# First batch's LayerNorm tiles divided among three engines, and the weights' preparation moved behind them

### What does this kernel compute?

```python
x = L0_attn_query                                  # (8, 1024, 512), float32
x = x + attention(layernorm(x), in_proj, out_proj) # causal, 16 heads of 32
x = x + ffn(layernorm(x), wf, uf, wi, ui, wc, uc, wo, uo, ...)

def layernorm(x, eps=1e-05):
    m = jnp.mean(x, axis=-1, keepdims=True)
    v = jnp.var(x, axis=-1, keepdims=True)
    return (x - m) / jnp.sqrt(v + eps)

def ffn(x, ...):          # a recurrence over the 8 sequences
    ft = sigmoid(xt @ wf.T + c @ uf.T + bf)
    it = sigmoid(xt @ wi.T + c @ ui.T + bi)
    gt = tanh(xt @ wc.T + c @ uc.T + bc)
    c = ft * c + it * gt
    ...
    return tanh(x @ wo.T + c_final @ uo.T + bo)
```

### Which lines change?

`first_center` on VectorE subtracts the mean and scales in one operation for tiles 2 to 7; ScalarE keeps both operations for tiles 0 and 1 and only converts the others to float16. GpSimd makes the low parts of tiles 2, 3, 4 and 6, VectorE those of 0, 1, 5 and 7. The steps of weights 1 and 2 stand behind the last tile, the transposes of tiles 0 and 1 ahead of the second half's moments, and eight filling matmuls (`keep_busy`) are gone.

```diff
+FIRST_BY_SCALAR, FIRST_LOWS = 2, ((0, 1, 5, 7), (2, 3, 4, 6))
...
     add("weight_low", 0)
-    first_split(0, 4)
-    add("first_low", 0)
-    add("first_low", 1)
+    for t in range(TT // 2):
+        add("first_center", t)
+        add("first_high", t)
+    for t in range(TT // 2):
+        add("first_low", t)
     add("token_stats", 0, 3)
-    add("first_low", 2)
-    add("first_low", 3)
+    first_turns(0, 2)
     add("first_moments", 1)
-    first_turns(0, 4)
+    first_turns(2, 4)
+    for t in range(TT // 2, TT):
+        add("first_center", t)
+        if t + 1 < TT:
+            add("first_high", t)
+    for t in range(TT // 2, TT - 1):
+        add("first_low", t)
+    keys(0, 0)
+    add("first_high", TT - 1)
+    first_turns(4, 6)
+    add("keys_low", 0, 0)
+    add("first_low", TT - 1)
+    first_turns(6, 8)
+    add("fill_ones", 0)
     add("weight_tops", 1)
-    first_split(4, 6)
-    keys(0, 0)
-    add("first_low", 4)
+    keys(0, 1)
     add("weight_turn", 1)
     add("weight_scale", 1)
-    first_split(6, 8)
-    for t in (5, 6, 7):
-        add("first_low", t)
-    add("keys_low", 0, 0)
-    add("keep_busy", 8)
-    first_turns(4, 8)
     add("weight_high", 1)
-    add("fill_ones", 0)
     add("weight_tops", 2)
-    keys(0, 1)
+    add("keys_low", 0, 1)
+    keys(1, 0)
     add("weight_turn", 2)
     add("weight_scale", 2)
-    add("keys_low", 0, 1)
     add("weight_low", 1)
     add("weight_high", 2)
     add("weight_low", 2)
     add("masks")
     add("shift_rows", 2)
-    keys(1, 0)
     keys(1, 1)
     add("queries", 0)
...
             def first_high_(t):      # ScalarE
-                act.wait_ge(first_centered, t + 1)
...
+                if t < FIRST_BY_SCALAR:
...
+                act.wait_ge(first_normed, t - FIRST_BY_SCALAR + 1)
+                nc.scalar.activation(first_parts[:, t, 0], xs_first[:, t], ACT.Copy).then_inc(first_high, 1)
...
+            def first_low_(t):       # GpSimd
+                if t not in FIRST_LOWS[1]:
+                    return
+                pool.wait_ge(first_high, t + 1)
+                nc.gpsimd.tensor_tensor(first_parts[:, t, 1], xs_first[:, t], first_parts[:, t, 0], ALU.subtract
+                                        ).then_inc(first_low[1], 1)
...
+            def first_center(t):     # VectorE
+                if t < FIRST_BY_SCALAR:
+                    return
+                dve.wait_ge(moments_done, t // (TT // 2) + 1)
+                nc.vector.tensor_scalar(xs_first[:, t], xs_first[:, t], token_moments[:, 0, t:t + 1],
+                                        token_moments[:, 1, t:t + 1], ALU.subtract, ALU.mult).then_inc(first_normed, 1)
```

More of the change, by code:

```diff
@@ L166, in second_tiles @@
                 make_tile(t)
[L168 to L172, removed]
     def first_turns(first, last):
@@ L572, in build @@
         tile_normed, tile_high, tile_low, tile_copied = sem("tile_normed"), sem("tile_high"), sem("tile_low"), slots("tile_copied")
-        first_centered, first_high, first_low, first_turned = sem("first_centered"), sem("first_high"), slots("first_low"), slots("first_turned")
+        first_centered, first_normed, first_high = sem("first_centered"), sem("first_normed"), sem("first_high")
+        first_low, first_turned = slots("first_low"), slots("first_turned")
         xs_loaded, stats_done, var_done, eps_added = slots("xs_loaded"), sem("stats_done"), sem("var_done"), sem("eps_added")
@@ L916, in first_turn @@
                 pe.wait_ge(made, MADE_FIRST)
-                pe.wait_ge(first_low[t % 2], t // 2 + 1)
+                by = int(t in FIRST_LOWS[1])
+                pe.wait_ge(first_low[by], FIRST_LOWS[by].index(t) + 1)
                 turn_parts(use, lambda l, e: first_parts[:, t, l, e * P:(e + 1) * P])
@@ L1183, in first_center @@
             def first_center(t):
-                act.wait_ge(moments_done, t // (TT // 2) + 1)
+                if t >= FIRST_BY_SCALAR:
+                    return
+                act.wait_ge(moments_done, 1)
                 nc.scalar.activation(xs_first[:, t], xs_first[:, t], ACT.Identity, bias=minus_mean[:, t:t + 1]
@@ L1188, in first_high_ @@
             def first_high_(t):
-                act.wait_ge(first_centered, t + 1)
-                nc.scalar.activation(first_parts[:, t, 0], xs_first[:, t], ACT.Copy, scale=token_moments[:, 1, t:t + 1]
-                                     ).then_inc(first_high, 1)
+                if t < FIRST_BY_SCALAR:
+                    act.wait_ge(first_centered, t + 1)
+                    nc.scalar.activation(first_parts[:, t, 0], xs_first[:, t], ACT.Copy, scale=token_moments[:, 1, t:t + 1]
+                                         ).then_inc(first_high, 1)
+                    return
+                act.wait_ge(first_normed, t - FIRST_BY_SCALAR + 1)
+                nc.scalar.activation(first_parts[:, t, 0], xs_first[:, t], ACT.Copy).then_inc(first_high, 1)
             def first_copy(t):
@@ L1429, in first_moments @@
                 pool.wait_ge(made, MADE_FIRST)
-                nc.gpsimd.tensor_scalar(minus_mean[:, some], token_moments[:, 0, some], -1.0, None, ALU.mult
-                                        ).then_inc(eps_added, 1)
+                if half == 0:
+                    nc.gpsimd.tensor_scalar(minus_mean[:, 0:FIRST_BY_SCALAR], token_moments[:, 0, 0:FIRST_BY_SCALAR], -1.0, None,
+                                            ALU.mult).then_inc(eps_added, 1)
                 nc.gpsimd.tensor_tensor(var_eps[:, some], token_moments[:, 1, some], eps[:, some], ALU.add).then_inc(eps_added, 1)
-                pool.wait_ge(eps_added, 2 * (half + 1))
+                pool.wait_ge(eps_added, half + 2)
                 nc.gpsimd.tensor_tensor(token_moments[:, 1, some], var_eps[:, some], power[:, some], ALU.pow).then_inc(moments_done, 1)
+            def first_low_(t):
+                if t not in FIRST_LOWS[1]:
+                    return
+                pool.wait_ge(first_high, t + 1)
+                nc.gpsimd.tensor_tensor(first_parts[:, t, 1], xs_first[:, t], first_parts[:, t, 0], ALU.subtract
+                                        ).then_inc(first_low[1], 1)
             def weight_low(i):
@@ L1445, in tile_moments_ @@
                 nc.gpsimd.tensor_tensor(var_eps[:, some], tile_moments[:, 1, some], eps[:, some], ALU.add).then_inc(eps_added, 1)
-                pool.wait_ge(eps_added, half + 5)
+                pool.wait_ge(eps_added, half + 4)
                 nc.gpsimd.tensor_tensor(tile_moments[:, 1, some], var_eps[:, some], power[:, some], ALU.pow).then_inc(moments_done, 1)
@@ L1457, in token_moments_ @@
                 nc.gpsimd.tensor_tensor(var_eps[:, :], token_moments[:, 1], eps[:, :], ALU.add).then_inc(eps_added, 1)
-                pool.wait_ge(eps_added, b + 5)
+                pool.wait_ge(eps_added, b + 4)
                 nc.gpsimd.tensor_tensor(token_moments[:, 1], var_eps[:, :], power[:, :], ALU.pow).then_inc(moments_done, 1)
@@ L1495, in residual @@
                 nc.gpsimd.tensor_tensor(x1_all[:, b], x1_all[:, b], zx[b], ALU.add).then_inc(out_done[0], 1)
-            run({"constants": constants, "first_moments": first_moments, "tile_moments": tile_moments_, "tile_low": tile_low_,
+            run({"constants": constants, "first_moments": first_moments, "first_low": first_low_, "tile_moments": tile_moments_, "tile_low": tile_low_,
                  "fill_probabilities": fill_probabilities, "fill_ones": fill_ones, "weight_low": weight_low,
@@ L1559, in tile_copy @@
                                           ).then_inc(tile_copied[1], 1)
+            def first_center(t):
+                if t < FIRST_BY_SCALAR:
+                    return
+                dve.wait_ge(moments_done, t // (TT // 2) + 1)
+                nc.vector.tensor_scalar(xs_first[:, t], xs_first[:, t], token_moments[:, 0, t:t + 1],
+                                        token_moments[:, 1, t:t + 1], ALU.subtract, ALU.mult).then_inc(first_normed, 1)
             def first_low_(t):
+                if t not in FIRST_LOWS[0]:
+                    return
                 dve.wait_ge(first_high, t + 1)
-                nc.vector.scalar_tensor_tensor(first_parts[:, t, 1], xs_first[:, t], token_moments[:, 1, t:t + 1],
-                                               first_parts[:, t, 0], ALU.mult, ALU.subtract).then_inc(first_low[t % 2], 1)
+                if t < FIRST_BY_SCALAR:
+                    low = nc.vector.scalar_tensor_tensor(first_parts[:, t, 1], xs_first[:, t], token_moments[:, 1, t:t + 1],
+                                                         first_parts[:, t, 0], ALU.mult, ALU.subtract)
+                else:
+                    low = nc.vector.tensor_tensor(first_parts[:, t, 1], xs_first[:, t], first_parts[:, t, 0], ALU.subtract)
+                low.then_inc(first_low[0], 1)
             def first_copy(t):
@@ L1797, in residual @@
                 nc.vector.tensor_tensor(x1_all[:, b], x1_all[:, b], zx[b], ALU.add).then_inc(out_done[1], 1)
```

(2 more changed lines are left out.)

### What did one profiled run look like?

How to read it: one execution, slowest core, us unless ns; L and a number is a source line. 1 busy time by engine, 2 the same in 40 slices (tenths; PEclk the granted TensorE clock), 3 DMA queues, 4 the chain that set the end, 5 groups by cost and what they waited for, 6 DMA issues and landing times.

```text
span 782.4 us, 21434 instructions; the slowest of 8 cores (774.5 to 782.4 us)
## 1 busy us (share of the span) xinstructions
PE 731.1 (93%) x8391; PEld 467.6 (60%) x8391; DVE 525.2 (67%) x1245; ACT 466.9 (60%) x955; POOL 383.8 (49%) x385
## 2 busy tenths in 40 slices
PE   7999897789999999999999999999989899999992
PEld 3455564454555556555555555565555589999991
DVE  5888757957877887787688768665654318533445
ACT  3737655555766676787677768866665644322223
POOL 6156557737765774777487568633332424000003
PEclk9999999999999999999999999999999999999997
DMA  8634666475666559577856656445963410400002
GB/s 248 210 82 140 180 159 173 106 226 150 192 197 183 163 164 247 156 195 205 243 142 217 173 167 198 136 109 162 273 196 89 135 74 15 137 3 2 3 3 107
DMA packets 74179, 116.58 MB, mean 149 GB/s; under 512 B 25824, under 2 KB 37088, under 8 KB 72160
## 3 DMA queue, kind: packets, MB, share of 16 engines
q1 hardware_dynamic: 66592, 106.95, 47.0%
q10 hardware_dynamic: 7488, 8.27, 4.2%
HBM read 72.13 MB, written 14.73 MB: 111 GB/s over the span
## 4 chain that ended last, share of the span: by engine, by line
PE 72%; DVE 9%; ACT 5%; DMA 5%; issue 4%; ACTq 1%; SPq 1%; POOLq 1%; POOL 1%; DVEq 0%
PE ps L883 55%; PE ps L1059 6%; PE ps L1039 4%; PE ps L1010 3%; DMA piece<-in_w_ff 2%; PE ps L1004 2%; ACTq L1291 1%; PE ps L894 1%; DVE stats L1528 1%; DMA v<-x_dram 1%; DVE xt L1619 1%; DMA v<-in_w_att 1%; PE ps L1041 1%; DMA xs<-in_x_nat 1%; SPq L743 1%
## 5 line engine op out<-in xcount | busy, mean ns | idle before, releaser
L1476 POOL TENSOR_TENSOR pt<-p,pt 128x512 f16<-128x512 f32 (+7 forms) x256 | 206.4, 813 | 223.0 <-ACT p L1273 222.3
L883 PE MATMUL ps<-xn,w_in 128*128 128x512 f16 (+1 forms) x1152 | 209.9, 327 | 1.1 <-DVE xn L1558 0.5
L883 PE MATMUL ps<-w_in,xn 128*128 128x512 f16 x768 | 184.7, 378 | 0.0
L1270 ACT ACTIVATE pt<-ps,exp_scale 128x512 f16<-128x512 f32 (+7 forms) x256 | 128.6, 502 | 40.4 <-PE ps L1041 35.4
L883 PEld LDWEIGHTS ps<-xn,w_in 128*128 128x128 f16 x1152 | 88.7, 98 | 77.7 <-issue 14.4
L1273 ACT ACTIVATE p<-ps,exp_scale 128x512 f32<-128x512 f32 (+7 forms) x256 | 129.7, 507 | 1.7 <-POOL pt L1476 1.7
L1059 PEld LDWEIGHTS ps<-v,pt 128*128 128x128 f16 x2048 | 93.7, 98 | 49.0 <-issue 6.7
L1660 DVE CUSTOM_DVE_ANT_0 unmaxed<-ps,mask_q,mx_from 128x512 bf16<-128x512 f32 x128 | 93.9, 749 | 35.7 <-PE ps L1010 34.6
L883 PEld LDWEIGHTS ps<-w_in,xn 128*128 128x128 f16 x768 | 72.6, 97 | 74.3 <-DVE v L1634 0.4
L1059 PE MATMUL ps<-v,pt 128*128 128x65 f16 x2048 | 104.5, 193 | 3.1 <-ACT o_raw L1299 2.1
L1039 PE MATMUL ps<-qs,ks 128*128 128x128 f16 (+7 forms) x1024 | 78.0, 195 | 10.1 <-ACT qs L1256 8.9
(11 more groups left out here) (166 smaller groups left out, 980.1 us busy)
## 6 DMA issues: line engine op xcount, KB each, us to landing
ks<-kstage SPq DMA_DIRECT2D x264, 64.0 KB, 2.3
piece<-in_w_ff SPq DMA_DIRECT2D x64, 256.0 KB, 4.5
xs<-in_x_nat SPq DMA_DIRECT2D x24, 512.0 KB, 6.1
xt<-in_x_t SPq DMA_DIRECT2D x24, 512.0 KB, 4.8
ff_dram<-piece_parts SPq DMA_DIRECT2D x32, 256.0 KB, 4.3
ks<-kstage ACTq DMA_DIRECT2D x120, 64.0 KB, 2.5
moments<-moments_dram SPq DMA_DIRECT2D x6, 1024.0 KB, 6.7
xn<-ff_dram SPq DMA_DIRECT2D x4, 1024.0 KB, 7.4
```

The costliest lines, as they stand in the source:

```text
L883: last = nc.tensor.matmul(out, lhs(x, e), rhs(y, e), start=start and e == 0 and k == 0, stop=stop and e == EC - 1 and k == len(PASSES) - 1 ...
L1270: nc.scalar.activation(pt_v[:, u, 0, :, u * OWN:NQ], bank, ACT.Exp, scale=exp_scale[:, 0:1])
L1476: nc.gpsimd.tensor_tensor(pt_v[:, u, 1, :, u * OWN:NQ], p32[:, count % 2, :, 0:NQ - u * OWN], pt_v[:, u, 0, :, u * OWN:NQ], ALU.subtract). ...
```

### What were the times without the change?

| | |
|---|---|
| time, median of 3 | 805.57 us (783.15 to 850.97) |
| profiled execution, its own time | 784.48 us |
| its span, slowest core | 782.4 us (cores 774.5 to 782.4) |
| PE (TensorE matmul) busy | 731.1 us, 93% |
| DVE (VectorE) busy | 525.2 us, 67% |
| ACT (ScalarE) busy | 466.9 us, 60% |
| POOL (GpSimd) busy | 383.8 us, 49% |
| chain that ended last, by engine | PE 72%, DVE 9%, ACT 5%, DMA 5% |

### What did the forecast say?

TensorE was taken to bound the kernel (93% of the span); of 3.1 us gained at the tiles, VectorE's row leaves 0.5 us, the loop unchanged: 783.5 us, 0.5 us or so under the undisturbed level before; range 779 to 808 us.

### Faster or slower?

About level: a run takes 0.32% more time than it did.

| | before | changed |
|---|---|---|
| time, median of 19 | 785.13 us (782.96 to 850.97) | 787.27 us (784.51 to 893.86) |
| ratio, 95% interval | | 1.0032 (1.0021 to 1.0044) |
| profiled execution, its own time | 784.48 us | 788.37 us |
| its span, slowest core | 782.4 us | 786.6 us |
| its spans, mean of the 8 cores | 777.5 us | 781.6 us |

The change makes the kernel 0.32% slower, about 2.5 us.

What follows compares the result with a forecast made beforehand.

Steps and rivals of the forecast that it cites:

- What bounds the kernel here: Ahead of the loop: TensorE's gapless matmuls from 33.79 to 44.45 us; their end counts, not when the tiles are ready.
- That the gain is given back through VectorE: Behind the last tile: both weight maxima on VectorE make TensorE wait 0.9 and 0.8 us; 0.5 us left of 3.1.
- the gain of 3.1 us at the tiles: Ahead of the loop: second half's keys start at about 30.7 instead of 33.8 us, first half's about 0.9 us earlier.
- The way that it named to the other side: Ahead of the loop: VectorE 3 us later through GpSimd collisions, queries wait, dearer start kept to the end, 787 us.
- What a delay here is worth: From the start to the end: loop unchanged, so the 0.5 us gain, or a dearer start, is kept to the end.

### Why was the prediction wrong?

The prediction was a gain of 0.5 us; measured was a ratio of 1.0032 (1.0021 to 1.0044), 2.5 us longer. The range held the time, the direction was wrong.

The main cause, as the runs show it: the new order puts the preparation of two weights in one row on VectorE, from the last tile's copy to 45.2 us, with two round trips to TensorE in it, and TensorE waits for it twice. Before, the first of the two maxima and its round trip were done between 23.4 and 27 us. The order alone, without the new division of the tiles, starts the values' matmuls 3.1 us late and costs 3.1 ± 0.4 us a core. The changed kernel with 1.7 us taken out of that row (the second maximum over a quarter of its columns) loses its cost: 0.1 ± 0.4 us instead of 2.3 ± 0.4. The new division alone, in the old order, costs 0.75 ± 0.4 us and gains nothing, for VectorE gets the work that ScalarE loses.

- **What bounds the kernel here: right.** It said that the stream of matmuls on TensorE for keys, queries and values counts, and not when the eight tiles are ready. The second half's keys do start 1.3 us earlier (32.36 against 33.64 us, mean of the cores), and nothing of it arrives.
- **That the gain is given back through VectorE: right in kind.** Both maxima now stand behind the last tile, and TensorE was to wait 0.9 us for the second one and 0.8 us for the low part of the queries' weight. It waits 1.16 and 0.95 us. From the last tile's copy to the end of the last low part, that of the values' weight, the count was 12.7 us, and it is 13.0.
- **The step that failed: the gain of 3.1 us at the tiles, which was to pay for this.** The first half's keys were to start 0.9 us earlier, the last tile to be copied at 30.7 us and, counted on from there, the matmuls of keys and queries ahead of the values to end at 43.9 instead of 44.45 us. On the profiled core the last copy ends at 32.28 us and those matmuls at 45.72 us, 1.6 and 1.8 us later than counted.
- **Where the 1.6 us went.** 0.9 us was missing at the first half already: its keys start at 23.61 us against 23.60 (mean of the cores 23.55 against 23.46). VectorE now normalises tiles 2 and 3 ahead of the low part of tile 0, so TensorE turns the first tile at 18.85 instead of 17.91 us (mean of the cores 18.79 against 17.85). From there TensorE is the limit itself: the transposes of a tile and the three filling matmuls behind them take 1.09 us, and the four tiles follow without a wait. Another 0.4 us came from VectorE beside GpSimd, the one thing that the prediction priced as if alone: TensorE waited 0.39 us for a low part that took VectorE 1.64 instead of 0.68 us (0.38 or 0.39 us on each of the eight cores). The last 0.3 us cannot be placed, since the prediction gives no times between.
- **The way that it named to the other side** was VectorE 3 us late through collisions with GpSimd, and 787 us. The time came near that, but VectorE was 1.6 us late, and collisions account for at most 0.4 us of it.
- **What a delay here is worth: wrong by its size.** It took a moved start as kept to the end one for one. In the kernel before, filling matmuls ahead of the first queries that delay the values by 1.25 us cost 0.45 ± 0.2 us, and more of them, for 3.2 us, cost 2.5 ± 0.4 us, so the loop absorbs part of a small delay.

How much VectorE lost beside GpSimd: of the six normalisations the median is 0.54 us, but the last one, begun while GpSimd made a low part, took 1.385 us. VectorE's next low part (two inputs in SBUF), also begun beside GpSimd, took 1.64 us, and its twin 0.68 us alone. GpSimd's own took 1.30 us on average instead of 1.16. That is 1.8 us on VectorE, most of it in time in which TensorE had other work.

The Trainium skill, on the page "SBUF — State Buffer", section "SBUF: two separate sides", says that VectorE and GpSimd have a pair of SBUF ports in common, which one of them holds for a whole instruction, and that a VectorE operation takes it in its faster two-port mode or when it has two inputs in SBUF and GpSimd reads SBUF too. The trace agrees for the low part with its two inputs: 1.64 us beside GpSimd and 0.68 us alone. The normalisation, with one input, took between 0.536 and 1.385 us, but no trace shows in which mode it ran.

What stays open is the size. The late start of 1.4 us explains 0.5 to 1.1 us, by the two delays with filling matmuls; the changed kernel pays 2.3. The rest can be seen by the first copy of attention results on ScalarE, the mean of the cores again: 96.2 us before, 98.2 and 98.1 us in two executions of the changed kernel, 97.0 and 97.2 us in two of the kernel with six filling matmuls. In between lies one load of the third batch's tokens that VectorE waits for. On the slowest core, the chain of waits of the kernel before:

```profile
85.57 6.33 DMA xs<-in_x_nat
```

and of the changed kernel:

```profile
87.03 7.66 DMA xs<-in_x_nat
```

By the mean of the cores the load starts at 85.4 us before, at 86.8 and 86.9 in the changed kernel and at 86.6 both times with six filling matmuls, so its start does not tell the last two apart. Its length does: 7.3 and 7.0 us in the changed kernel against 6.3 and 6.5 with the filling matmuls, and 6.6 before. Why, none of the runs tells; one or two executions of each are few, and it may be scatter.

Another part of the rest goes with TensorE's granted clock. Where the changed kernel ran beside the kernel before for its 2.3 ± 0.4 us, the mean granted clock of its cores was 0.9878 against 0.9887; with six filling matmuls it was the same as before within 0.0003. Among the executions of the kernel before, a core whose mean clock was lower by 0.001 had a span longer by about 0.7 us. By that estimate 0.6 us of the 2.3 would belong to the clock, and 1.6 or 1.7 are left. Whether the change lowers the clock or this is scatter was not tried.

That GpSimd slows VectorE is read from durations: with the new order alone, where GpSimd makes no low parts, all eight low parts on VectorE took 0.74 to 0.75 us on every core. They are another operation, which scales and subtracts at once, so the comparison is near and not exact. The changed kernel with GpSimd's low parts alone taken back was not run.

### What carries over to other kernels?

Work of an engine that looks harmless in the middle of a stretch may be filling idle time there; moved behind the stretch, it becomes a row of its own. Before moving a step away from a critical chain, follow the next thing that needs its result, and count the engine's whole row up to it, round trips included. Before counting a gain from faster steps, check that the engine behind them has room for it: here TensorE turned the first tiles one after another without a wait, and the faster tiles gave the first half nothing. And price operations that are to run on VectorE and GpSimd at once by rows in which both were busy, then ask who waits for them.

### What did the runs show of the hardware that was not expected?

A VectorE operation of 0.68 us took 1.64 us beside GpSimd work, 2.4 times as long, with the same 1.64 us on all eight cores. The times fit a wait for the operation that GpSimd was in: that one ended at 27.14 us and VectorE's at 27.70, 0.56 us later. The collision falls on VectorE more than on GpSimd, whose operations grew from 1.16 to 1.30 us on average. Six filling matmuls that delay the whole stream by 1.26 us could not be found in the ratio of times (1.0000, then 1.0006). And among the cores kept for the mean spans of the kernel before, the mean granted clock lay between 0.981 and 0.994; a difference of 0.001 went with about 0.7 us of a core's span.
